# The causal mask of a linear-attention layer moved from VectorE to GpSimd

## The edit

For chunks 5 to 31, 27 of 32, the mask is applied by GpSimd's `affine_select`, which keeps an element where query index minus partition (key index) is at least 0, and writes 0 elsewhere. It comes after the transfers that GpSimd issues in the iteration. VectorE's in-place multiplication is left out for those chunks and stays for chunks 0 to 4. TensorE waits on a new semaphore for the chunks of GpSimd. The last chunk's mask, which VectorE did in the code behind the loop, is also GpSimd's.

```diff
+        g_mask = sem("g_mask")
...
+            def masked(c):
+
+                if c < 5:
+                    pe.wait_ge(v_mask, c + 1)
+                else:
+                    pe.wait_ge(g_mask, c - 4)
...
                 scores_ready(i - 1)
-                pe.wait_ge(v_mask, i - 1)
+                masked(i - 2)
                 pe.wait_ge(a_A, 4 * (i - 1))
...
             scores_ready(N - 1)
-            pe.wait_ge(v_mask, N - 1)
+            masked(N - 2)
...
-            pe.wait_ge(v_mask, N)
+            masked(N - 1)
             from_state(N - 1)
             from_chunk(N - 1)
...
                 rope(i)
                 divide(i - 2)
-                causal(i - 1)
                 residual1(i - 5)
                 feature(i)
...
             divide(N - 2)
-            causal(N - 1)
             residual1(N - 3)
...
+            def causal(c):
+
+                gp.wait_ge(a_A, 4 * (c + 1))
+                av = Asb[c % 2][:].rearrange("p (h t) -> p h t", t=128)
+                gp.affine_select(out=av, in_=av, pattern=[[0, H], [1, 128]],
+                                 compare_op=ALU.is_ge, fill=0.0, base=0,
+                                 channel_multiplier=-1).then_inc(g_mask, 1)
...
                 if NR <= i - 4 < N - NX:
                     load_r(i - 4)
+                if i <= N:
+                    causal(i - 1)
```

## The computation

```python
x = x + _L0_attn_ref(_layernorm(x, axis=-1), Wq, Wk, Wv, Wo)
x = x + _L0_ffn_ref(_layernorm(x, axis=-1), weight)     # h @ sign(weight).T

# attention: q, k, v projected, q and k rotated (rope), then phi = elu + 1
def step(carry, qkv):
    K_sum, KV = carry
    q_t, k_t, v_t = qkv
    K_sum = K_sum + k_t
    KV = KV + k_t[..., :, None] * v_t[..., None, :]
    num = jnp.einsum('bhd,bhde->bhe', q_t, KV)
    den = jnp.maximum(jnp.einsum('bhd,bhd->bh', q_t, K_sum), EPS)
    return ((K_sum, KV), num / den[..., None])
_, Y = jax.lax.scan(step, init, (qT, kT, vT))
return Y @ Wo.T
```

## The kernel as it stood

| quantity | value |
|---|---|
| median time, slowest core | 647.64 us (647.17 to 693.41, 3 runs) |
| profiled execution, span of its slowest core | 646.8 us (core 1; the cores 641.6 to 646.8 us) |
| TensorE matmul busy | 629.1 us, 97% |
| VectorE busy | 470.4 us, 73% |
| ScalarE busy | 363.1 us, 56% |
| GpSimd busy | 57.6 us, 9% |
| the mask on VectorE, all 32 chunks | 38.7 us, mean 1208 ns |

### One profiled run, no edit

How to read it: one execution, slowest core, us unless ns; L and a number is a source line. 1 busy time by engine, 2 the same in 40 slices (tenths; PEclk the granted TensorE clock), 3 DMA queues, 4 the chain that set the end, 5 groups by cost and what they waited for, 6 DMA issues and landing times.

```text
span 646.8 us, 14108 instructions; the slowest of 8 cores (641.6 to 646.8 us)
## 1 busy us (share of the span) xinstructions
PE 629.1 (97%) x4653; PEld 307.8 (48%) x4653; DVE 470.4 (73%) x811; ACT 363.1 (56%) x606; POOL 57.6 (9%) x105
## 2 busy tenths in 40 slices
PE   6899897999999999999999999999999999999998
PEld 2344453444444444444444444444444444444444
DVE  3388678587777787777778777778877777875775
ACT  3566777856655556664555665455566446555321
POOL 9000001000000000000000000000000000000000
PEclk8999999999999999999999999999999999999999
DMA  8999999457676667666666666666665756545546
GB/s 176 175 180 194 181 147 159 98 116 180 155 171 140 142 144 163 158 154 147 155 149 154 151 158 165 140 145 142 168 158 148 180 130 148 116 120 116 141 106 188
DMA packets 179079, 97.99 MB, mean 151 GB/s; under 512 B 161856, under 2 KB 162496, under 8 KB 179008
## 3 DMA queue, kind: packets, MB, share of 16 engines
q1 hardware_dynamic: 161904, 44.13, 38.0%
q0 software_dynamic: 17104, 52.96, 31.2%
HBM read 51.18 MB, written 16.78 MB: 105 GB/s over the span
## 4 chain that ended last, share of the span: by engine, by line
PE 87%; DMA 6%; DVE 2%; ACT 2%; issue 2%; POOL 0%; SPq 0%; DVEq 0%; ACTq 0%; POOLq 0%
PE R L219 76%; DMA kT<-phi 3%; DMA xr<-x 3%; PE R L289 2%; PE R L341 2%; PE R L264 2%; PE R L318 2%; PE R L330 1%; PE R L333 1%; ACT vaug L942 0%; DVE rot L684 0%; DVE rot L702 0%; DVE bn L623 0%; POOL wq L1088 0%; PE R L233 0%
## 5 line engine op out<-in xcount | busy, mean ns | idle before, releaser
L219 PE MATMUL R<-wo,YT 128*128 128x512 bf16 x512 | 115.5, 379 | 0.0
L219 PE MATMUL R<-wv,lnAT 128*128 128x512 bf16 x464 | 106.6, 383 | 2.7 <-DMA kT<-phi 2.7
L219 PE MATMUL R<-wq,lnAT 128*128 128x512 bf16 x464 | 105.0, 379 | 0.6 <-ACT lnAT L917 0.6
L219 PE MATMUL R<-wk,lnAT 128*128 128x512 bf16 x464 | 105.0, 379 | 0.5 <-ACT Asb L974 0.5
L925 ACT CAST qk<-R 128x512 bf16<-128x512 f32 x64 | 36.7, 591 | 115.9 <-PE R L219 115.8
L219 PE MATMUL R<-wf,lnBT 128*128 128x512 bf16 x448 | 101.3, 379 | 0.0
L684 DVE TENSOR_TENSOR rot<-qk,tabS_s 128x2048 bf16<-128x2048 bf16 (+1 forms) x36 | 39.8, 1105 | 65.4 <-ACT qk L933 65.0
L219 PEld LDWEIGHTS R<-wo,YT 128*128 128x128 bf16 x512 | 48.3, 98 | 53.8
L219 PEld LDWEIGHTS R<-wv,lnAT 128*128 128x128 bf16 x464 | 45.6, 98 | 58.7 <-issue 5.0
L950 ACT ACTIVATE qk<-qk 128x2048 bf16<-128x2048 bf16 (+1 forms) x36 | 62.5, 1737 | 18.5 <-DVE qk L704 18.4
L219 PEld LDWEIGHTS R<-wk,lnAT 128*128 128x128 bf16 x464 | 45.2, 98 | 55.2 <-issue 0.6
(11 more groups left out here) (82 smaller groups left out, 674.7 us busy)
## 6 DMA issues: line engine op xcount, KB each, us to landing
xs<-x POOLq DMA_DIRECT2D x28, 512.0 KB, 6.0
out<-xr POOLq DMA_DIRECT2D x28, 512.0 KB, 3.5
xr<-x POOLq DMA_DIRECT2D x25, 512.0 KB, 5.2
wq<-wqT POOLq DMA_DIRECT2D x4, 512.0 KB, 16.7
wk<-wkT POOLq DMA_DIRECT2D x4, 512.0 KB, 28.8
wv<-wvT POOLq DMA_DIRECT2D x4, 512.0 KB, 39.2
wo<-woT POOLq DMA_DIRECT2D x4, 512.0 KB, 52.3
wf<-wfT POOLq DMA_DIRECT2D x4, 512.0 KB, 34.6
```

The costliest lines, as they stand in the source:

```text
L219: m = pe.matmul(bank(b), lhs[:, k, :], w[:, k * D + half * 512:k * D + half * 512 + 512], start=(k == 0), stop=(k == 7))
```

## Expected

The prediction took TensorE to bound the kernel, busy for 300.00 of 300.00 us. It summed 647.6 minus 0 plus 0 to 1 us and expected 647.8 us, between 645 and 658 us.

## Measured

New time over old: 1.0142, so slower.

The changed kernel takes 656.26 us (median of five executions; four of them lie between 655.82 and 656.91), the kernel before 647.66 us in the same comparison: 8.6 us more. The ratio on record is 1.0142, 95% interval 1.0126 to 1.0159 (the two medians alone give 1.0133). The point of the prediction was 647.8 us. Single executions far above the rest (718.36 us here, where the cores of one die showed a lower clock, 693.41 us of the kernel before, 755.88 and 758.02 us of the first experiment) have no part in the ratios and their intervals.

The account below looks back on a forecast made before the run.

Parts of the forecast that it names:

- the two engines in each other's way: GpSimd and VectorE in SBUF: 4 us standstill or 15.5 us selection, about 1.3 us per iteration, 682 us; over 2% slower 0.16.
- TensorE bounds the kernel, so VectorE's relief brings nothing: Iterations: 1.21 us each off VectorE, some 31 us over 26, saves about nothing because TensorE does not wait for VectorE.
- The mask would come in time: GpSimd's selection, estimated 4 to 6 us, fits 14 us in an iteration and, barely, 6.4 us in the tail.
- The slack of 2.65 us on VectorE's side: Quotient ends at 309.51 us, next query projection starts at 312.16 us; this slack was called several times the likely delay.
- The length of an iteration: An iteration was taken to last 18.8 us, from one store issue at 299.70 us to the next at 318.46 us.

Follow-up runs that it names:

- the first experiment: The changed kernel with GpSimd's selection also waiting for VectorE's max of the running iteration: 646.28 us, ratio 0.9996 to the kernel before.

## Looking back

### Why the prediction was right about TensorE and the mask, and wrong about the reserve

The main cause of the loss is an overlap that stretches a VectorE operation, in a loop that has next to no reserve. In one iteration VectorE rotates q and k (two products and their sum), takes min and max of the result, and forms the quotient of an earlier chunk, for which TensorE's next query projection waits. In the affected iterations the selection on GpSimd is running when VectorE reaches its min, and the min takes 2.30 us instead of 0.69 us. The loop through VectorE and ScalarE then lasts 19.56 us, and TensorE, whose own work is 19.15 us an iteration, has to follow it. With one wait more, which starts the selection only after VectorE's max, the kernel took 646.28 us, 0.9996 of the kernel before (0.9977 to 1.0015), against 1.0142 for the change.

The measured 656.26 us lies inside the stated range of 645 to 658 us, and that is luck. The forecast was 647.8 us with at most 1 us for the change, the price named for the two engines in each other's way was 682 us, and nothing in the working leads to a loss of 8.6 us or to an upper end of 658 us.

- **TensorE bounds the kernel, so VectorE's relief brings nothing.** Right for the kernel before and for the relief. With VectorE's mask left out and no selection in its place the time was 1.0004 of before (0.9987 to 1.0021). On the cores of the changed kernel that pay, TensorE no longer sets the pace.
- **The mask would come in time.** Right, in the iterations and in the tail: TensorE never waits for the selection. Its duration was wrong: I estimated 4 to 6 us, and it takes 2.00 us where it meets nothing.
- **The two engines could get in each other's way.** This was named as the strongest way to be slower, and it is what happened. It was sized with a stall of 4 us in all 26 iterations; it is 1.61 us, 24 times on the slowest core (22 times in the min, twice in the max behind it; 39.5 us in all). Of that, about 1.1 us is given back by the mask that VectorE no longer applies: from the start of the clearing of the state slot to the start of the residual it was 310.88 - 309.68 = 1.20 us in an iteration of before and is 311.64 - 311.54 = 0.10 us after. The net is 0.5 us.
- **The slack of 2.65 us on VectorE's side, "several times the likely delay".** This is the step that failed. The likely delay was never sized, and the distance between the quotient and the query projection was a stock, built up over many iterations, and not what each iteration can take. The trace of before shows the stock growing. Its core 1, the end of a quotient and the start of the query projection behind it, early and late:

```profile
137.30 0.28 DVE L598 TENSOR_TENSOR Ysb<-R,rden 128x128 bf16<-128x128 f32 x1
...
139.84 3.62 PE L219 MATMUL R<-wq,lnAT 128*128 128x512 bf16 x16
...
576.30 0.28 DVE L598 TENSOR_TENSOR Ysb<-R,rden 128x128 bf16<-128x128 f32 x1
...
580.23 3.62 PE L219 MATMUL R<-wq,lnAT 128*128 128x512 bf16 x16
```

The distance is 139.84 - 137.58 = 2.26 us early and 580.23 - 576.58 = 3.65 us late. What one iteration adds is seen if two are read instead of one. The same core, starts of rope (the rotation of q and k) on VectorE and of the query projection on TensorE, with ScalarE's part between:

```profile
244.98 1.23 DVE L684 TENSOR_TENSOR rot<-qk,tabS_s 128x2048 bf16<-128x2048 bf16 x1 [2.52 <-ACT qk L933]
...
254.72 3.62 PE L219 MATMUL R<-wq,lnAT 128*128 128x512 bf16 x16
...
261.63 1.24 ACT L892 ACTIVATE lnA<-xs,nmr,rstd 128x1024 bf16<-128x1024 f32 x1 [0.55 <-DVE nmr L645]
...
262.78 1.05 ACT L933 CAST qk<-R 128x512 bf16<-128x512 f32 x2
...
264.00 1.23 DVE L684 TENSOR_TENSOR rot<-qk,tabS_s 128x2048 bf16<-128x2048 bf16 x1 [2.52 <-ACT qk L933]
...
273.87 3.62 PE L219 MATMUL R<-wq,lnAT 128*128 128x512 bf16 x16
```

VectorE comes back to the same place after 264.00 - 244.98 = 19.02 us, TensorE after 273.87 - 254.72 = 19.15 us. VectorE gains 0.13 us in an iteration like this, and loses some of it again in others: four of this core's iterations between the two readings above took 19.36 to 19.38 us, so the distance grew by 1.39 us in 23 iterations, 0.06 us each. A delay that comes back in every iteration and is longer than that uses up the stock. VectorE is 73% busy by the page and yet part of a loop with under 1% of reserve, since it waits 2.52 us in each iteration for ScalarE's copy of the projection, and ScalarE, ahead of that copy, waits for VectorE's layer-norm statistics (0.55 us here). The change adds 0.5 us: 19.02 + 0.5 = 19.5 us, measured 19.56 us. Half an operation more on VectorE, 0.43 us and its gap, with no selection on GpSimd, gave the kernel before the same 19.56 us and 1.0169 of its time (1.0146 to 1.0191). Some 24 iterations times 0.41 us are 10 us; the change cost 8.6 us by the medians of the slowest cores. Within one execution the slowest core was 654.3 - 642.8 = 11.5 us behind a core that ran without the stall, and some of its iterations lasted 19.9 us.

- **The length of an iteration.** I read 18.8 us from the issues of two stores. GpSimd issues a store only when another transfer has landed (it had waited 14.99 and 13.38 us for one in these two), so their distance varies with it; the query projections are 19.15 us apart. With 18.8 us for TensorE the loop of VectorE could not be compared with it.

Why only some cores pay, as the trace suggests: both orders keep themselves up. Where VectorE is ahead, min and max are over when the scores are evicted and the selection may start, the loop is short, and it is TensorE that sets the pace. Where it is late, the selection starts first, the stall makes it late again, and TensorE waits for it. From 193 us on the quotient ended 3.4 to 3.8 us ahead of the query projection on a core without the stall, and 0.15 us ahead of it in every iteration of the slowest core. Core 0 of the execution changed over at about 425 us. Its timeline:

```profile
405.31 2.58 POOL L1123 TENSOR_SCALAR_AFFINE_SELECT Asb<-Asb 128x2048 bf16<-128x2048 bf16 x1 [1.26 <-ACT Asb L980]
406.14 2.30 DVE L712 TENSOR_SCALAR qk<-rot 128x2048 bf16<-128x2048 bf16 x1
...
425.69 0.69 DVE L712 TENSOR_SCALAR qk<-rot 128x2048 bf16<-128x2048 bf16 x1
426.49 0.69 DVE L715 TENSOR_SCALAR rot<-rot 128x2048 bf16<-128x2048 bf16 x1
426.49 0.81 POOL L1110 DMA_DIRECT2D xr<-x  x1 [4.33 <-DMA out<-xr]
427.31 2.02 POOL L1123 TENSOR_SCALAR_AFFINE_SELECT Asb<-Asb 128x2048 bf16<-128x2048 bf16 x1
```

A store that landed late held up GpSimd's load, and with it the selection, until min and max were over; from there on that core ran without the stall. That this delay was what turned it is read from the trace and was not tested by a run of its own.

The Trainium skill, page "SBUF — State Buffer", section "Who interferes with whom", says that VectorE in its two-port modes, which `tensor_scalar` can take, and GpSimd exclude each other for a whole instruction, and that whichever issues first wins. By that rule the trace agrees in most places: a min behind a selection waits until it ends (2.30 us against 0.69 us), and of the 32 mins and maxes whose record starts before that of a selection beside them, 26 kept their 0.69 us. The other six waited all the same. Both kinds, first core 3 and then core 2:

```profile
147.74 0.69 DVE L712 TENSOR_SCALAR qk<-rot 128x2048 bf16<-128x2048 bf16 x1
147.84 2.46 POOL L1123 TENSOR_SCALAR_AFFINE_SELECT Asb<-Asb 128x2048 bf16<-128x2048 bf16 x1 [1.72 <-ACT Asb L980]
...
503.32 2.79 DVE L715 TENSOR_SCALAR rot<-rot 128x2048 bf16<-128x2048 bf16 x1
503.54 2.02 POOL L1123 TENSOR_SCALAR_AFFINE_SELECT Asb<-Asb 128x2048 bf16<-128x2048 bf16 x1
```

The min ahead by 0.10 us kept its time and the selection took longer; the max ahead by 0.22 us lost and the selection kept its time. So the order of two starts in the trace does not always say which one goes first; what decided these cases stays open. The same section says that VectorE with two SBUF inputs contends with a GpSimd instruction that reads SBUF. The trace agrees there too: the selection that was given 0.50 us after the start of a sum of 1.23 us took 2.59 us instead of 2.00 us.

### What to carry to other kernels

When work goes to GpSimd beside a busy VectorE, look in the timeline at which VectorE operations would stand beside it, and have the new work wait for the end of those that get held up; a wait that makes an engine later can make the kernel faster. And do not expect a gain from it where another engine sets the pace: even without the overlap the kernel was only as fast as before. Read the reserve of an engine as the difference of two periods, the same instruction in successive iterations, against the period of the engine that sets the pace: the distance between two events of one iteration is a stock that a recurring delay uses up. Compare the cores of one run when the slowest sets the time; a loss that only some of them have can come from an order in which two engines happen to meet.

### What the runs showed of the hardware

- The affine selection on GpSimd took 2.00 us for 128 x 2048 bf16 in place, against 1.21 us for VectorE's product with a mask tile.
- A `tensor_scalar` of VectorE on 128 x 2048 bf16 that came up behind a running selection went from 0.69 to 2.30 us. Where it was ahead it mostly kept 0.69 us and the selection got longer (2.46 us with a lead of 0.10 us).
- A `tensor_tensor` of the same size with both inputs in SBUF kept 1.23 us, and the selection got longer (2.59 us when it started 0.50 us behind). In 78 of the 79 overlaps on the eight cores the `tensor_tensor` had started first, so the other order is hardly seen.
- VectorE's quotient on 128 x 896, which reads PSUM, kept 1.09 us beside a running selection, and a selection that met nothing else kept its 2.00 us.
- With the selection cut in two, VectorE's operation got its turn between the halves in some iterations (1.39 us) and waited out both in others (2.57 us).
